# Second attention: maxima turned one slot later, VectorE's side-step evacuations one slot behind, side steps rescheduled

## What was changed

- `turn_maxima` of a group of four heads is issued in the following slot, behind that slot's first scores and ahead of the weighing; the copy to `negT` (`take_turned`) follows VectorE's maximum of that slot. The last group is turned behind the last round.
- VectorE evacuates the side steps of slot h-1 after the maximum of slot h, where it evacuated those of slot h after the maximum of slot h.
- `PLAN` is laid out anew; the splitting steps of VectorE and ScalarE (`high_parts`, `mid_parts`, `rest_parts`, `low_parts`) go one to three slots later.
- Behind the last round the weighing of heads 8 to 11 stands ahead of the second scores of head 12.

```diff
--- before.py
+++ after.py
@@ -435,9 +435,9 @@
 
 
 
-        PLAN = {1: ("turn z",), 3: ("project",), 5: ("back 0", "back 1"), 6: ("parts 4",), 7: ("turn out", "parts 5"),
-                8: ("output",), 9: ("parts 6",), 10: ("parts 7",), 11: ("parts 0",), 12: ("parts 1",),
-                13: ("parts 2",), 15: ("parts 3",)}
+        PLAN = {2: ("turn z",), 4: ("project",), 5: ("back 0",), 6: ("back 1",), 7: ("parts 5",), 8: ("turn out",),
+                9: ("output", "parts 4"), 10: ("parts 6",), 11: ("parts 7", "parts 0"), 12: ("parts 2",),
+                13: ("parts 1",), 14: ("parts 3",)}
         FINISH = ("back 0", "back 1", "turn out", "output")
         FIRST = ["parts 4", "parts 5", "parts 6", "parts 7", "turn z", "project", "parts 0", "parts 1", "parts 2", "parts 3"]
         BANK = {"turn z": 0, "project": 1, "back 0": 0, "back 1": 1, "turn out": 1, "output": 0}
@@ -1127,11 +1127,12 @@
                         exp(b, hb)
                     if not after and h == 2:
                         deviation(5, 0, EARLY)
+                    if after and h == 5:
+                        for k in range(HP):
+                            high_parts(k)
                     for step in planned(h, before, after):
                         side_step(step, v + 1, 1 - par)
-                    if after and h in (3, 4):
-                        high_parts(h - 3)
-                    if after and h == 6:
+                    if after and h == 8:
                         mid_parts(v + 1)
                     if h == 12:
                         take_half(v, 0)
@@ -1654,40 +1655,40 @@
                 st.wait()
                 dve.tensor_tensor(part[1], m, part[0], ALU.subtract).then_inc(neg_ready, 1)
 
+            def take_turned(n, k):
+
+                dve.wait_ge(neg_turned, n)
+                dve.tensor_copy(negT[k], NEGB).then_inc(negt_ready, 1)
+
             def route_row(t):
                 normalise(t, Z[:, t, :]).then_inc(zr_ready, 1)
 
             def round_(v, par, half, before=True, after=True):
                 for h in range(H):
                     row_max(v, h)
+                    if h % LAG == 0 and (h or before):
+                        take_turned(NG * v + h // LAG, (h // LAG - 1) % 2)
+                    if h % LAG == LAG - 1:
+                        max_parts(v, h // LAG)
+                    if h:
+                        for step in planned(h - 1, before, after):
+                            side_step(step, v + 1, 1 - par)
                     if after and h == 0:
                         zs(v + 1)
                     if not after and h == 2:
                         norm_stats(5, 0, EARLY)
                     if not after and 2 < h < EARLY + 3:
                         route_row(h - 3)
-                    g = h // LAG
-                    if h % LAG == LAG - 1:
-                        max_parts(v, g)
-                    todo = planned(h, before, after)
-                    first = len(todo) - 1 if h % LAG == LAG - 1 else len(todo)
-                    first = max(first, 0)
-                    for step in todo[:first]:
-                        side_step(step, v + 1, 1 - par)
-                    if h % LAG == LAG - 1:
-
-                        dve.wait_ge(neg_turned, NG * v + g + 1)
-                        dve.tensor_copy(negT[g % 2], NEGB).then_inc(negt_ready, 1)
-                    for step in todo[first:]:
-                        side_step(step, v + 1, 1 - par)
                     if after and h == 2:
                         rest_parts(v + 1, 1, half, 1 - par)
-                    if after and h == 4:
+                    if after and h == 5:
                         low_parts(v + 1, 1)
-                    if after and h == 5:
+                    if after and h == 7:
                         rest_parts(v + 1, 0)
-                    if after and h == 7:
+                    if after and h == 9:
                         low_parts(v + 1, 0)
+                for step in planned(H - 1, before, after):
+                    side_step(step, v + 1, 1 - par)
 
             zs(0)
             for step in FIRST:
@@ -1706,6 +1707,7 @@
                 for k in range(2):
                     steps[k].leave(B // 2 - 1)
             round_(B - 1, 1, 0, after=False)
+            take_turned(NG * B, (NG - 1) % 2)
             for step in FINISH:
                 side_step(step, B + 1, 1)
 
@@ -2228,18 +2230,13 @@
             def round_(v, par, loads, before=True, after=True):
                 for h in range(H):
                     first_scores(v, par, h)
-
+                    if h % LAG == 0 and (h or before):
+                        turn_maxima(*((v, h // LAG - 1) if h else (v - 1, NG - 1)))
                     if h % LAG == 0 and (h >= 2 * LAG or before):
                         weigh(*lagged(v, par, h, 2 * LAG))
                     if h >= LAG or before:
                         second_scores(*lagged(v, par, h, LAG))
-                    todo = planned(h, before, after)
-                    first = 1 if h == LAG - 1 else len(todo)
-                    for step in todo[:first]:
-                        side_step(step, v + 1, 1 - par, loads)
-                    if h % LAG == LAG - 1:
-                        turn_maxima(v, h // LAG)
-                    for step in todo[first:]:
+                    for step in planned(h, before, after):
                         side_step(step, v + 1, 1 - par, loads)
 
             pe.wait_ge(b_in, 96)
@@ -2260,8 +2257,9 @@
             for k in range(2):
                 pe.wait_ge(ev_side[k], steps[k].now())
             round_(B - 1, 1, 0, after=False)
+            turn_maxima(B - 1, NG - 1)
+            weigh(B - 1, 1, H - 2 * LAG)
             second_scores(B - 1, 1, H - LAG)
-            weigh(B - 1, 1, H - 2 * LAG)
             for h in range(H - LAG + 1, H):
                 second_scores(B - 1, 1, h)
             weigh(B - 1, 1, H - LAG)
```

## The program it belongs to

```python
Q, K, V = proj(q, Wq, bq), proj(k, Wk, bk), proj(v, Wv, bv)   # (B, 16, 256, 16)
scores = jnp.einsum('bhqd,bhkd->bhqk', Q, K) / jnp.sqrt(jnp.float32(dk))
attn = jax.nn.softmax(scores, axis=-1)
out = jnp.einsum('bhqk,bhkd->bhqd', attn, V)
x = x + out.transpose(0, 2, 1, 3).reshape(B, S, D) @ Wo.T + bo
```

## Where the time went without the edit

| | before |
|---|---|
| time, median of 3 | 805.84 us (805.29 to 806.25) |
| profiled execution: time, span | 806.08 us, 804.3 us |
| busy in the span: TensorE, VectorE, ScalarE, GpSimd | 647.2, 530.8, 416.0, 209.3 us |
| first scores of the second attention | 408.3 to 655.5 us |
| mean granted TensorE clock of the span | 0.907 of full speed |

### Its profile

The page is one execution under the profiler, slowest core; times in us unless marked ns, Lnnn a source line. Parts: engine busy times, 40 slices in busy tenths (PEclk is TensorE's granted clock), DMA queues, the critical chain, the costliest instruction groups (busy, mean ns, idle before and its releaser), DMA issues.

```text
span 804.3 us, 16268 instructions
## 1 busy us (share of the span) xinstructions
PE 647.2 (80%) x5592; PEld 488.8 (61%) x5593; DVE 530.8 (66%) x1155; ACT 416.0 (52%) x659; POOL 209.3 (26%) x247
## 2 busy tenths in 40 slices
PE   3478879884999957899478898898898794279996
PEld 3367767663444436688356666666666473279995
DVE  8788777658436999545457687776776643635553
ACT  7478767663447989533246564564655432012221
POOL 1363949000004850100221120120120000045662
PEclk9699999996999969999769999999999877579999
DMA  8820000001000010000500000000007122033330
GB/s 224 236 44 2 3 1 2 2 2 53 0 0 0 0 53 0 1 0 0 209 1 2 2 2 1 0 0 0 0 0 235 53 79 105 0 88 94 109 94 22
DMA packets 28567, 34.60 MB, mean 43 GB/s; under 512 B 6035, under 2 KB 23701, under 8 KB 28389
## 3 DMA queue, kind: packets, MB, share of 16 engines
q1 hardware_dynamic: 25572, 25.79, 10.6%
q0 software_dynamic: 2944, 8.13, 3.4%
HBM read 25.72 MB, written 7.47 MB: 41 GB/s over the span
## 4 chain that ended last, share of the span: by engine, by line
PE 56%; DVE 22%; ACT 13%; issue 6%; DMA 1%; DVEq 1%; POOL 0%; ACTq 0%; POOLq 0%
PE PS L2036 6%; PE PS L2303 5%; PE PS L2104 5%; PE PS L2313 5%; PE PS L2217 4%; DVE negm L1645 3%; PE PS L2077 3%; PE PS L2201 2%; PE PS L2148 2%; PE PS L1913 2%; PE PS L2189 2%; PE PS L2203 2%; PE PS L2163 2%; DVE neg L1312 2%; PE PS L1976 2%
## 5 line engine op out<-in xcount | busy, mean ns | idle before, releaser
L1645 DVE TENSOR_REDUCE negm<-PS 128x2 f32<-128x512 f32 x128 | 86.2, 684 | 11.6 <-PE PS L2189 10.9
L2036 PE MATMUL PS<-zT,wspace 128*128 (+1 forms) x192 | 84.4, 602 | 2.8 <-DVE zT L1449 2.8
L2201 PE MATMUL PS<-arena 96*128 96x256 bf16 x256 | 66.7, 285 | 2.5 <-ACT sig L1113 1.8
L1113 ACT ACTIVATE pt_more<-PS 128x512 f32<-128x512 f32 x64 | 38.3, 598 | 57.0 <-PE PS L2203 55.4
L2036 PEld LDWEIGHTS PS<-zT,wspace 128*128 128x128 f32 x192 | 37.0, 194 | 49.0 <-issue 40.6
L2203 PE MATMUL PS<-sig,select_row 96*128 96x256 bf16 x256 | 66.5, 284 | 0.0
L1312 DVE TENSOR_REDUCE neg<-PS 128x4 f32<-128x512 f32 x64 | 43.9, 686 | 20.8 <-PE PS L1933 20.6
L2189 PE MATMUL PS<-arena 96*128 96x256 bf16 x256 | 51.0, 283 | 7.7 <-DVE negm L1645 5.6
L889 ACT ACTIVATE sig<-PS 128x512 f32<-128x512 f32 x64 | 38.4, 599 | 34.9 <-PE PS L1965 34.9
L740 POOL DMA_INDIRECT arena<-rows_zx,row_src x23 | 24.5, 1066 | 109.2 <-DVE row_src L1812 102.5
L2148 PE MATMUL PS<-identb,zT 128*96 128x128 bf16 x512 | 42.0, 230 | 13.1 <-DVE zT L1582 6.8
(11 more groups left out here) (302 smaller groups left out, 1662.6 us busy)
## 6 DMA issues: line engine op xcount, KB each, us to landing
arena<-in_L_ffn_W_dram SPq DMA_DIRECT2D x2, 4096.0 KB, 14.0
zT<-in_ctx_dram SPq DMA_DIRECT2D x4, 512.0 KB, 9.4
X<-in_x_dram SPq DMA_DIRECT2D x4, 512.0 KB, 10.1
rows_zx<-X SPq DMA_DIRECT2D x4, 512.0 KB, 4.1
rows_zx<-zT SPq DMA_DIRECT2D x4, 512.0 KB, 3.0
arena<-work SPq DMA_DIRECT2D x4, 400.0 KB
pt_more<-in_ctx_dram SPq DMA_DIRECT2D x1, 1024.0 KB, 5.2
zT<-in_ctx_dram SPq DMA_DIRECT2D x1, 1024.0 KB, 5.3
```

The source lines that it names most:

```text
L1113: act.activation(PT[h % NPT], st_bank[h % 2], ACT.Exp, scale=float(HD) ** -0.5).then_inc(e_done, 1)
L1645: dve.tensor_reduce(negm[:, :, h], s_bank[h % 2], AX.X, ALU.max, negate=True).then_inc(max_done, 1)
L2036: ins = pe.matmul(PS[:, f, :], wT[:, k, P * f:P * f + P], zT[:, k, ds(cc * CH, CH)], start=(k == 0), stop=(k == KD - 1))
L2201: pe.matmul(st_bank[h % 2][:, k, :], stackT[par][1][:, h, P * k:P * k + P], stackT[par][0][:, h, :], start=True, stop=False)
```

## Forecast, written ahead of the run

TensorE was taken to bound the second attention, with small waits. Gains of 9.6 us in waiting and 3 us in clock, against 5 us at the first turning, net about 8: 805.84 to 798 us, 80% range 789 to 808.

## Measured

Run time went up by 2.3%.

The changed kernel takes 823.23 us (821.3 to 824.67) beside 806.0 us (805.29 to 806.25) of the kernel before: ratio 1.0227, 95% interval 1.0205 to 1.0248, so 17.2 us slower. Its profiled execution took 824.44 us with a span of 822.7 us.

The account below looks back on a forecast made before the run.

Parts of the forecast that it names:

- TensorE sets the time with small waits: Second attention: TensorE busy 27.47 of a 31.20 us round, VectorE 23.31; largest named wait, before turnings, about 15 us.
- turning a slot later relieves that wait: TensorE ahead of each turning of the maxima: 1.2 of 1.9 us waiting goes in each of 8 rounds, 9.6 us.
- the weighing behind the turning hides the copy of the turned maxima: Each turning: weighing matmuls placed behind it cover the copy; no size of its own, within the 9.6 us gain.
- VectorE no longer has to wait for a side step before its next maximum: VectorE between maxima: the wait for a side step goes; no size of its own was given.
- the first turning: First four slots: projection no longer covers it; waits about 0.7 us longer than others are relieved, 5 us over seven rounds.
- the shared bank of `parts 1` and `parts 3`: Parts 1 and 3 in neighbouring slots share a bank and may cost a little; no size given.
- half of the clock dips: Rounds with a clock dip: about half, four or so, stay; two times 1.6 us gained, 3 us.
- The slower end: VectorE delays first turning and parts 3's bank by over 1.2 us a round net, more dips: 812 us; slower 0.15.

## Looking back

### Why the prediction was wrong

**Main cause of the measured outcome.** The kernel got 17.2 us slower (806.0 to 823.23) because the new plan took the side steps out of slots 3 and 15, whose TensorE work had covered VectorE's reducing and splitting of the maxima, and put `parts 1` and `parts 3` in neighbouring slots on one bank. With the projection moved back from slot 4 to 3 and `parts 3` from 14 to 15, and all else of the change kept, the kernel took 805.98 us, level with the kernel before. In a steady round of the changed kernel these places hold 1.18, 0.54 and 0.94 us of idle TensorE, of which the kernel before has only 0.30; all three went with the two moves, and a round at a clock of 1.00 then took 29.2 to 29.5 us for 31.9. The round grew by 2.3 us at the same granted clock of 1.00, 1.7 us of it idle time. Which of the two moves gives more was not tried by itself.

- **That TensorE sets the time with small waits, of which the turning's is the largest: right.** 14.4 us stand ahead of the turnings in the whole attention, where about 15 were worked out.
- **That turning a slot later relieves that wait by 1.2 us a round, 9.6 us in all: this step failed.** The whole wait grew from 14.4 to 20.6 us. In a round at a clock of 1.00 the turnings other than the first were relieved by 0.1 us, from 1.22 (0.92 and 0.30) to 1.11 (0.57 and 0.54). The two first-score matmuls that now stand ahead of a turning are little cover (0.38 us); the side step of the slot before is the larger one (0.61 us for a `parts`, 1.89 for the projection), and the new plan left none in slots 3 and 15. With the turning alone moved, in the plan of before, the wait did fall, but by 4.5 us (to 9.9).
- **That the weighing behind the turning hides the copy of the turned maxima: failed too.** The wait of the second scores for that copy grew from 0.6 to 6.4 us, and to 9.1 us with the turning alone moved, since the copy now stands behind one more maximum of VectorE.
- **That VectorE no longer has to wait for a side step before its next maximum: so it was, but it gained nothing by itself.** VectorE's waits for side steps and turned maxima went, and its idle time before its maxima rose from 11.6 to 76.5 us, as it now waits there for TensorE. This is no sign of loss: with the two side steps moved back it is 55.4 us, in a kernel 17.2 us faster. What the later evacuations are worth hangs on the plan. With the turning moved they cost 17.2 us in the plan of before (797.26 to 814.47) and saved 9.3 in the new plan (832.55 to 823.23). The prediction had no term for this. One at a time, the moved turning, the later evacuations and the new plan give -8.0, +14.8 and +25.8 us, 32.6 in all (21.4 with the fastest execution of the new plan), and together 17.2.
- **That the first turning, of heads 0 to 3, would wait longer since the projection no longer covers it, 0.7 us a round net and 5 us over seven: right in kind, too small.** It went from no wait to 1.18 us and 1.03 us in turn, 6.6 us over the six rounds between the first and the last. The turning of heads 12 to 15, behind the other slot emptied, was not seen: 0.30 became 0.54 us.
- **That the shared bank of `parts 1` and `parts 3` may cost a little: 0.94 us a round**, 6.6 us over seven rounds. It was named and left out of the sum. Against it stand 0.93 us a round that the first scores of slot 11 waited in the kernel before and no longer do, which was not foreseen either.
- **That half of the clock dips would go, 3 us: too high.** Before, four of the five rounds behind the first had a stretch at the low clock (31.2 us each, 29.6 without one); in the changed kernel every second round has, and the mean clock of the six rounds rose only from 0.95 to 0.96. With the turning moved alone all went: five rounds in a row of 29.6 to 29.7 us, a clock of 0.98 over the six, 797.26 us in all. The rounds are no shorter than before's round without a dip, so there the gain came as clock and not as waiting.
- **The last two rounds were not looked at: 8.9 us of the loss.** The last two rounds took 75.8, 69.9, 73.4 and 70.6 us in the four kernels with the later evacuations, 64.5, 63.4, 68.2 and 69.0 in the four without, with clocks of 0.82 to 0.89 and 0.88 to 0.95. It is why moving two side steps back ends level with before although its six rounds are 9.4 us shorter. In the last round the later evacuations put each emptying of the router's bank behind one more maximum; that this is what stretches the two rounds is argued from the traces and not shown, as a kernel with the evacuations of before in the last round alone was not tried. In the new plan, where the stretch is 73.4 us with the later evacuations and 69.0 without, the plan has a part in it too.
- **The slower end was named in its main mechanism**, the first turning and the bank of `parts 3` both held up by VectorE, but given as 812 us and a chance of 0.15. The trace of the kernel before had the sign that a side step was the cover: the projection, 1.89 us of TensorE, stands right ahead of the turning of heads 0 to 3, and that turning does not wait.

One more thing adds to the wait ahead of the turning in slot 4. VectorE's cast of the high parts of the maxima takes 0.17 us, but 0.56 behind slot 3 in seven rounds of either kernel, and in the changed kernel's round it ends within 0.02 us of the end of GpSimd's 1.04 us cast beside it (509.61 + 0.56 and 509.11 + 1.04 us). The Trainium skill, "SBUF — State Buffer", section "Who interferes with whom", has VectorE's casts in a 2-port mode and GpSimd share one port pair as an exclusive lock: the second "fully blocks". The trace agrees in the ends of the two casts; GpSimd's times are rough. Before the change TensorE had the projection to do in that time.

### What to carry to other kernels

When a step that waits for another engine is moved to the next slot, ask what work stands between the last input that the other engine needs and the step, and keep that work in the plan; work behind the step covers only what follows it. Lay out such a plan with the new order of evacuations in hand, and look for two steps in neighbouring slots on one buffer, since an evacuation a slot late can turn these into stalls (here 0.94 us a round). Pieces of a schedule are not additive: here one piece cost 17 us in one layout and saved 9 in the other, so each needs a run in the layout that it will live in, its first and last rounds included. Compare rounds at the same granted clock before judging a wait: by their mean, six rounds were 2.4 us shorter with the later evacuations alone, and at a clock of 1.00 each was 1.2 us longer.

### What the runs showed of the hardware

- The clock fell in kernels whose single waits are short: a round of the kernel before with no wait over 1 us was granted 0.95 in the mean, with 0.50 (1.2 of 2.4 GHz) from 491 to 493 us, and the weighing ran in 1.94 us for 1.07 behind a wait of 0.92 us. The next round, with the same 0.92 us ahead of the same turning, kept 1.00. More idle time in a round did not by itself bring it down: the changed kernel's round of 31.90 us, with 5.5 us of it, was granted 1.00, where the round of before at 0.95 had 3.7. The Trainium skill, "TensorE: Matmul & The Clock Gate", section "A second HAM failure mode: psum-queue depth-cycling", tells of a kernel in which frequent small idle times between groups of matmuls make the clock go to and fro; the kernel before agrees in that its clock goes down and up in rounds with no single wait of TensorE over 1 us.
- The part behind the last maximum differs in clock though its instructions are the same: with the later evacuations alone, and with two side steps moved back, it ran at 0.78 and 0.79 and took 153.75 and 151.22 us, 148.30 at 0.83 in the kernel before. A low clock in the two rounds ahead of it does not decide this: the changed kernel had 0.87 there and then 0.85 and 146.83 us. What does stays open.
- The same kernel ran in two groups of times: the new plan alone took 819.86 us once, at a granted clock of 0.912, and 830 to 831 in four other executions, at 0.895 to 0.899.
